# Second attention of a two-block cross-attention kernel: last product on tiles of 128 rows, probabilities scaled before they are transposed; in the first attention one context piece is emptied one place earlier

## The chip, the cores and the metric

One NeuronCore of a Trainium2 chip runs the whole program. The time is the device time of one execution in microseconds (us), as the median of several. A profile of one execution gives the instructions of each engine: PE (TensorE, with its weight loads apart as PEld), DVE (VectorE), ACT (ScalarE), POOL (GpSimd) and SP (SyncE, which here issues every transfer).

## The reference, cut to what matters

Inputs: `x` of 32 x 100 x 512 and a context of 32 x 722 x 384, all fp32. Two blocks follow one another.

```
# block 0: 16 heads of 32
q = (x @ Wq + bq); k = (ctx @ Wk + bk); v = (ctx @ Wv + bv)
attn = softmax(q*SCALE @ k.T) @ v          # per head
out = attn @ Wo + bo
h = layernorm(out)*ln_g + ln_b;  h = gelu(h @ W1 + b1)
x = x + out + h @ W2 + b2
# block 1: one head, width 512, layernorm on both sides
q = layernorm(x) @ Wq.T + bq; k, v = layernorm(ctx) @ Wk.T + bk, layernorm(ctx) @ Wv.T + bv
hidden = softmax(q @ k.T) @ v @ Wd.T + bd
result = x + hidden
```

## The kernel before, in words

The program has five parts, one after the other: folding of weights, the queries of block 0, the **first attention** (`attention_phase`), the token part (output projection, feed-forward, layer norms, and the queries of block 1), and the **second attention** (`attention1_phase`). fp32 accuracy comes from splitting operands into a high and a low half of type fp32r, made by ACT (high, a copy) and DVE (low, a subtraction); a product then takes three matmuls (`PASSES`: high-high, high-low, low-high).

Each engine runs its own list of instructions in program order, and the lists meet at semaphores. A wait in front of an instruction therefore holds everything behind it on that engine.

**First attention.** It works through 32 batches (100 queries, 722 context rows each), in software pipeline: while batch `b` is scored head by head, the keys and values of `b+1` are projected and the context of `b+2` is transposed. The order inside a batch is written out by hand in the function `batch(b)` of each engine. The names there:
- `fill(far, f)`: PE transposes a piece `f` of the context of `b+2` into a bank of PSUM (L679); `fill_hi` (ACT, L832) and `fill_lo` (DVE, L963) empty the bank into the two halves `a_cT`.
- `keys(nxt, n)`: PE projects keys (L694); `key_hi` (ACT, L839) and `key_lo` (DVE, L971) empty the bank.
- `turn(b, h)`: PE transposes the 100 x 722 probabilities of head `h` in two halves, three transposes each, into two banks (L738). `turned(b, h)` empties one half by ACT (L854) and the other by DVE (L994).
- `score` (L725), `row_max` (DVE, L986), `exp` (ACT, L863), `rows` (values' projection, L707), `values` (L756).

Four banks of PSUM, numbered 0 to 3, serve all transposes and projections. The table `PLAN` gives for each step its bank; `wait_landing` makes PE wait until the step that last used this bank has been emptied. Three entries matter here:

```
("k1", 1, 2), ("f0", 2, 3),
("p0", 0, 1), ("q0", 0, 0), ("f1", 2, 1), ("p1", 0, 3), ("q1", 0, 0), ("w3", -1, 2),
("f2", 2, 1), ("k2", 1, 3), ("p2", 0, 1), ("q2", 0, 0),
```

`f0` (the first context piece of `b+2`) lands in bank 3, and the next user of bank 3 is `p1`, the first half of head 1's transposes. So `turn(b, 1)` can start only when `fill_lo(far, 0)` is done.

**Second attention.** One head of width 512, again 32 batches. The weights of keys and values are folded into the queries and into a matrix `bw` of 384 x 512, so a batch consists on PE of, in this order: `score(b)` (18 matmuls, L1860), `fill(b+1, 0)` (transposes of the normalised context, L1848), `values(b-1)` (36 matmuls, L1883), `fill(b+1, 1)`, `turn(b)` (L1872), `final(b-1)` (9 matmuls of 512 columns, L1893: the product with `bw`), `fill(b+1, 2)`. Two banks hold the transposes of the context: `fill(b+1, k)` has to wait until DVE's `fill_lo(b+1, k-1)` (L1984) has emptied them, half by half, and the last third of `score(b+1)` has to wait for `fill_lo(b+1, 2)`.

The side work per batch: ACT runs `exp` (L1930), normalises the context two batches ahead (`context_norm`, L1697, three tiles at two places), and empties: `fill_hi` (L1925), `turned` (L1936), `values_hi` (L1942: the high half of `b_uT`, the transposed sums), `normalise` (L1949: it divides the product of `final` by the softmax sum). DVE takes the row maximum and bias (L1991, L1993), `fill_lo`, statistics of the context three batches ahead (L1664, L1674), `values_lo` (L2001), and the reciprocal of the sums (L1997). POOL computes the inverse deviations and adds the residual (`add`, L1825); SP stores the 100 x 512 result (L1798) and loads the residual rows `b_x1` (L1720). The function `all_batches` runs batches 0 to 3 and 28 to 31 as straight code and the 24 between in a loop of six rounds of four.

## Time and profile before

| | |
|---|---|
| median of 3 runs | 2817.05 us (2816.86, 2817.05, 2820.19) |
| the profiled execution | 2816.36 us |
| its span, first to last instruction | 2814.6 us |
| PE busy | 2731.1 us (97% of the span) |
| DVE busy | 1636.2 us (58%) |
| ACT busy | 1590.2 us (56%) |
| POOL busy | 289.9 us (10%) |
| share of PE in the chain that ended last | 91% |

A row of the timeline gives the start in us, the duration in us, the engine, the source line, and the operation; neighbouring instructions of one line are merged (`x9`), and square brackets give idle time of the engine just before the row and what ended it. Matmuls are pipelined, so a merged PE row ends a little after the start of the next one.

### The profile page before, as it was taken

The numbers are of one execution on the slowest core, as the hardware profiler recorded it, in microseconds if no ns is written. First come the engines' busy times: TensorE is split into PE (matmuls) and PEld (weight loads), VectorE is DVE, ScalarE is ACT, GpSimd is POOL, SyncE is SP. The second block draws the span as 40 slices with busy tenths as digits, with TensorE's granted clock in tenths as the row PEclk, the third lists the DMA queues.
The fourth block names the chain that finished last, engine by engine and source line by source line (L and its number), as shares of the span: only waits on it lengthen the run. The fifth ranks groups of instructions, "written<-read, shape, count | busy, mean of one in ns | idle before, by whom it ended". The sixth has DMA issues, their size and how long they took to land.

```text
span 2814.6 us, 62041 instructions
## 1 busy us (share of the span) xinstructions
PE 2731.1 (97%) x24324; PEld 2366.8 (84%) x24324; DVE 1636.2 (58%) x3017; ACT 1590.2 (56%) x3438; POOL 289.9 (10%) x365
## 2 busy tenths in 40 slices
PE   8989999999999999999999989999999999799999
PEld 6978888888888888888888868989898989699998
DVE  4146666666666666666666655564646463666664
ACT  2346666666666666666666653433333334477775
POOL 0000000000000000000000000313132322222222
PEclk9999999999999999999999989999999999899999
DMA  6411111111212121212121134341424241755552
GB/s 217 160 56 44 33 39 38 33 44 27 50 26 51 26 51 26 51 26 51 26 51 29 32 82 106 93 111 54 104 60 99 63 95 48 185 153 157 159 159 57
DMA packets 276225, 209.31 MB, mean 74 GB/s; under 512 B 148497, under 2 KB 243089, under 8 KB 275986
## 3 DMA queue, kind: packets, MB, share of 16 engines
q1 hardware_dynamic: 275986, 205.89, 27.5%
q8 instruction: 178, 2.92, 0.5%
q14 instruction: 61, 0.50, 0.1%
HBM read 166.44 MB, written 39.41 MB: 73 GB/s over the span
## 4 chain that ended last, share of the span: by engine, by line
PE 91%; DVE 5%; issue 2%; DMA 1%; ACT 1%; POOL 0%; SPq 0%; POOLq 0%; DVEq 0%; ACTq 0%
PE a_ps L707 14%; PE a_ps L694 14%; PE a_ps L738 11%; PE t_ring L1304 10%; PE t_acc L1310 10%; PE a_ps L725 5%; PE a_ps L756 5%; PE b_sc L1883 4%; PE b_sc L1860 3%; PE a_ps L679 2%; PE t_ring L1285 2%; PE b_ff L1893 2%; PE b_tp L1848 2%; PE q_pq L424 2%; PE t_ring L1356 1%
## 5 line engine op out<-in xcount | busy, mean ns | idle before, releaser
L986 DVE TENSOR_REDUCE a_nmax<-a_ps 100x1 f32<-100x722 f32 x512 | 459.5, 903 | 116.1 <-PE a_ps L725 116.1
L994 DVE COPY a_pT<-a_ps 128x300 f32<-128x300 f32 x512 | 238.9, 467 | 386.0 <-PE a_ps L738 384.9
L863 ACT ACTIVATE a_pr<-a_ps,a_nmax 100x722 f32<-100x722 f32 x512 | 440.0, 860 | 23.5 <-DVE a_nmax L986 18.0
L707 PE MATMUL a_ps<-wv_hl,a_cT 128*128 128x512 f32 (+1 forms) x1728 | 436.7, 400 | 0.0
L738 PE MATMUL a_ps<-ident,a_pr 100*128 100x100 f32 (+1 forms) x3072 | 365.4, 255 | 18.2 <-DVE a_cT L963 14.1
L707 PEld LDWEIGHTS a_ps<-wv_hl,a_cT 128*128 128x128 f32 (+1 forms) x1728 | 304.0, 182 | 71.3 <-issue 0.2
L738 PEld LDWEIGHTS a_ps<-ident,a_pr 100*128 100x128 f32 (+1 forms) x3072 | 287.7, 139 | 87.5 <-issue 75.4
L854 ACT ACTIVATE a_pT<-a_ps 128x300 f32<-128x300 f32 x512 | 215.6, 421 | 198.7 <-PE a_ps L738 192.6
L1304 PE MATMUL t_ring<-t_zT,t_w 128*128 128x320 f32 x1920 | 295.8, 309 | 6.1 <-DVE t_zT L1466 6.1
L1304 PEld LDWEIGHTS t_ring<-t_zT,t_w 128*128 128x128 f32 x1920 | 289.3, 189 | 12.6 <-issue 7.2
L1310 PE MATMUL t_acc<-t_w,t_h_hl 128*128 128x512 f32 x1200 | 285.7, 390 | 0.0
L1500 DVE TENSOR_TENSOR t_h_hl<-t_h,t_h_hl 128x320 fp32r<-128x320 f32 x160 | 105.2, 658 | 293.8 <-ACT t_h_hl L1397 293.6
L1310 PEld LDWEIGHTS t_acc<-t_w,t_h_hl 128*128 128x128 f32 x1200 | 221.8, 188 | 42.5
L1394 ACT ACTIVATE t_h<-t_ring,t_b 128x320 f32<-128x320 f32 x160 | 84.6, 529 | 294.5 <-PE t_ring L1304 293.8
L694 PE MATMUL a_ps<-a_cT,wk_turned 128*128 128x362 f32 x1152 | 222.3, 337 | 0.0
L694 PE MATMUL a_ps<-a_cT,wk_hl 128*128 128x362 f32 x1152 | 214.8, 335 | 1.4 <-ACT a_vn L846 0.8
L1579 POOL TENSOR_TENSOR t_zn<-t_zn,t_rb 128x640 f32<-128x640 f32 x20 | 32.6, 1658 | 1763.4 <-DMA t_rb<-denominators 1763.4
L694 PEld LDWEIGHTS a_ps<-a_cT,wk_hl 128*128 128x128 f32 x1152 | 193.3, 191 | 5.1 <-issue 1.2
L725 PE MATMUL a_ps<-a_kt,a_qn 32*100 32x362 f32 x3072 | 192.3, 352 | 4.1 <-ACT a_pr L863 4.1
L694 PEld LDWEIGHTS a_ps<-a_cT,wk_turned 128*128 128x128 f32 x1152 | 187.2, 189 | 0.3 <-issue 0.2
L756 PE MATMUL a_ps<-a_pT,a_vn 128*32 128x100 f32 (+1 forms) x6144 | 161.4, 254 | 1.4 <-DVE a_pT L994 1.4
L756 PEld LDWEIGHTS a_ps<-a_pT,a_vn 128*32 128x32 f32 (+1 forms) x6144 | 132.8, 111 | 33.7 <-issue 23.2
(155 smaller groups left out, 3785.6 us busy)
## 6 DMA issues: line engine op xcount, KB each, us to landing
cn<-in_ctx_dram SPq DMA_DIRECT2D x48, 960.0 KB
t_w_raw<-in_L_xattn_W_dram SPq DMA_DIRECT2D x96, 256.0 KB, 2.8
b_cn<-in_ctx_dram SPq DMA_DIRECT2D x16, 960.0 KB
folded_queries<-t_wide SPq DMA_DIRECT2D x10, 960.0 KB, 5.6
b_tq<-folded_queries SPq DMA_DIRECT2D x64, 150.0 KB
xn<-in_x_dram SPq DMA_DIRECT2D x8, 800.0 KB
queries<-q_q SPq DMA_DIRECT2D x8, 800.0 KB, 4.5
a_qn<-queries SPq DMA_DIRECT2D x32, 200.0 KB, 5.4
```

What stands on the lines that cost most here:

```text
L694: last = nc.tensor.matmul(out[:, 0:SW], w[:, x, k, P * c:P * (c + 1)], cT[b.par][:, y, k, m0:m0 + SW], start=(k, x, y) == (0, HI, HI), sto ...
L707: last = nc.tensor.matmul(out[0:rows_of(t), :], cT[b.par][:, x, k, P * t:P * t + rows_of(t)], keep.wv_hl[:, y, k, :], start=(k, x, y) == ( ...
L725: last = nc.tensor.matmul(ps[0:N, at0:at0 + SW], qn[b.par][r:r + DH, half, x, c, :], kt[b.par][r:r + DH, y, c, half, :], start=(x, y) == ( ...
L738: last = nc.tensor.transpose(turned_half(h, n)[0:rows_of(t), at0:at0 + N], pr[:, h % 4, P * t:P * t + rows_of(t)], keep.ident[0:N, 0:N])
L756: last = nc.tensor.matmul(av[DH * j:DH * (j + 1), :], vn[b.par][0:rows_of(t), t, DH * h:DH * (h + 1)], pT[0:rows_of(t), q % 2, j, t, :], s ...
L854: nc.scalar.activation(pT[:, (h // 4) % 2, h % 4, TB:MT, :], turned_half(h, 1)[:, 0:AV].rearrange("p (t n) -> p t n", n=N), ACT.Copy).then ...
L863: nc.scalar.activation(pr[:, h % 4, :].rearrange("n (c m) -> n c m", c=2), scores(h % 2), ACT.Exp, bias=nmax[:, b.par, h:h + 1], accum_out ...
L986: nc.vector.tensor_reduce(nmax[:, b.par, h:h + 1], scores(h % 2), AX.XY, ALU.max, negate=True).then_inc(max_ready, 1)
L994: nc.vector.tensor_copy(pT[:, (h // 4) % 2, h % 4, 0:TB, :], turned_half(h, 0)[:, 0:AV].rearrange("p (t n) -> p t n", n=N)).then_inc(pT_re ...
L1304: ins = nc.tensor.matmul(out[:, 0:HALF], w1[:, j % 2, x, k, :], zT[:, y, k, HALF * half:HALF * (half + 1)], start=(k, x, y) == (0, HI, HI) ...
L1310: ins = nc.tensor.matmul(acc[i][:, 0:D], tile(h_hl[:, j % 2, x, :], i), w2[:, y, j, :], start=(j, x, y) == (0, HI, HI), stop=(j, x, y) == ...
L1883: last = nc.tensor.matmul(uu[:, N * k:N * (k + 1)], xk[b.slot][0:rows_of(t), t, P * k:P * (k + 1)], pT[0:rows_of(t), b.par, t, :], start=t ...
```

## The change

In the first attention two lists change by one place. ACT copies the high half of context piece 0 before it empties its half of head 0's transposes, and DVE subtracts the low half of that piece before the low half of key piece 1. PE's list is as before.

In the second attention, four things change:
- `final` runs once for 128 rows of the output, over batch boundaries: 3200 rows are 25 tiles (`finished(b)` says which tiles are complete with batch `b`). `b_uT` becomes a ring of 512 columns; a batch whose 100 columns cross the end of the ring is copied in two pieces (`pieces`, batches 5, 10, 15, 20, 25, 30). Batches 0, 4, 9, 13, 18, 22 and 27 complete no tile, so the batch behind each of them runs without `final`.
- The probabilities are scaled by the reciprocal of their sum on DVE, before PE transposes them; `turn` waits for that (`pr_scaled`).
- DVE adds the residual to the product of `final` straight from PSUM (`output`); ACT's `normalise`, the tile `b_y` and POOL's `add` are gone. Loads of the residual and stores of the result go by 128 rows.
- The loop of `all_batches` is gone: all 32 batches are straight code. Buffers move to other places of SBUF.

```diff
@@ ACT, first attention, batch
+                fill_hi(far, 0)
                 turned(b, 0)
-                fill_hi(far, 0)
@@ DVE, first attention, batch
                 turned(b, 0)
+                fill_lo(far, 0)
                 key_lo(nxt, 1)
 
-                fill_lo(far, 0)
                 row_max(b, 2)
@@ second attention
         def all_batches(eng, batch):
-            for slot in range(4):
-                batch(QuadBatch(0, slot), first=slot == 0)
-            with eng.Fori(1, B // 4 - 1) as quad:
-                for slot in range(4):
-                    batch(QuadBatch(quad, slot))
-            for slot in range(4):
-                batch(QuadBatch(B // 4 - 1, slot), last=slot == 3)
+            for n in range(B):
+                batch(QuadBatch(n // 4, n % 4), first=n == 0, last=n == B - 1)
+        def finished(b):
+            return range(N * b.n // P, N * (b.n + 1) // P)
...
+        def rows_over(b):
+            return (N * (b.n + 1) - 1 - URING) // P + 1
@@ POOL
-            def add(b):
...
-                nc.gpsimd.tensor_tensor(out[:, b.par, :], y[:, b.par, :], x1[:, b.slot, :], ALU.add).then_inc(out_ready, 1)
@@ PE
             def turn(b):
-                pe.wait_ge(exp_done, b.n + 1)
+                pe.wait_ge(pr_scaled, b.n + 1)
...
             def final(b):
-                pe.wait_ge(b_loaded, 16)
-                pe.wait_ge(uT_lo, b.n + 1)
-                wait(pe, y_ready, b.n)
...
+                for j in finished(b):
+                    pe.wait_ge(b_loaded, 16)
+                    pe.wait_ge(uT_lo, pieces_through(b))
+                    wait(pe, out_ready, j)
+                    at0 = P * j % URING
+                    for k in range(TC):
+                        for x, y_ in PASSES:
+                            last = nc.tensor.matmul(ff[:, 0:E], uT[:, x, k, at0:at0 + P], bw[:, y_, k, :],
...
@@ ACT
             def values_hi(b):
                 act.wait_ge(values_done, b.n + 1)
-                wait(act, final_done, b.n - 1)
-                nc.scalar.activation(uT[:, b.par, HI, :], uu[:, 0:TC * N], ACT.Copy).then_inc(uT_hi, 1)
-            def normalise(b):
...
-                nc.scalar.activation(y[:, b.par, :], ff[0:N, 0:E], ACT.Copy, scale=inv[:, b.par:b.par + 1]).then_inc(y_ready, 1)
+                if rows_over(b) > 0:
+                    act.wait_ge(final_done, rows_over(b))
+                for n0, at0, width in pieces(b):
+                    nc.scalar.activation(uT[:, HI, :, at0:at0 + width],
+                                         uu[:, 0:TC * N].rearrange("p (k n) -> p k n", n=N)[:, :, n0:n0 + width],
+                                         ACT.Copy).then_inc(uT_hi, 1)
@@ DVE
-            def inverse(b):
...
+            def normalise(b):
+                p = slice(b.par, b.par + 1)
+                dve.wait_ge(exp_done, b.n + 1)
+                nc.vector.reciprocal(inv[:, p], sums[:, p]).then_inc(inv_ready, 1)
+                dve.wait_ge(inv_ready, b.n + 1)
+                nc.vector.tensor_scalar(pr[:, b.par, :], pr[:, b.par, :], inv[:, p], None, ALU.mult).then_inc(pr_scaled, 1)
+            def output(b):
+                for j in finished(b):
+                    dve.wait_ge(final_done, j + 1)
+                    dve.wait_ge(x1_loaded[j % 4], (j // 4 + 1) * 16)
+                    wait(dve, out_stored[j % 2], j // 2 * 16)
+                    nc.vector.tensor_tensor(out[:, j % 2, :], ff[:, 0:E], x1[:, j % 4, :], ALU.add).then_inc(out_ready, 1)
@@ DVE, batch
                     context_stats(nc, dve, d, keep, b.after(3), range(0, TB))
+                normalise(b)
                 if not first:
                     values_lo(b.after(-1))
...
                     combine_stats(nc, dve, d, keep, b.after(3))
-                inverse(b)
+                if not first:
+                    output(b.after(-1))
```

How the lists read. DVE in the first attention, from the row maximum of head 1 to that of head 2 (`a_cT` is context, `a_kt` keys, `a_pT` turned probabilities), before:

```order
L963 TENSOR_TENSOR a_cT<-a_ps,a_cT 128x338
L971 SCALAR_TENSOR_TENSOR a_kt<-a_ps,bk,a_kt 128x362
L994 COPY a_pT<-a_ps 128x300
L971 SCALAR_TENSOR_TENSOR a_kt<-a_ps,bk,a_kt 128x362
L963 TENSOR_TENSOR a_cT<-a_ps,a_cT 128x384
L986 TENSOR_REDUCE a_nmax<-a_ps 100x1
```

and with the change:

```order
L963 TENSOR_TENSOR a_cT<-a_ps,a_cT 128x338
L971 SCALAR_TENSOR_TENSOR a_kt<-a_ps,bk,a_kt 128x362
L994 COPY a_pT<-a_ps 128x300
L963 TENSOR_TENSOR a_cT<-a_ps,a_cT 128x384
L971 SCALAR_TENSOR_TENSOR a_kt<-a_ps,bk,a_kt 128x362
L986 TENSOR_REDUCE a_nmax<-a_ps 100x1
```

The context piece (384 wide) and the second key piece have changed places; the list in front of the row maximum is as long as before.

PE in the second attention, batch 1 from its turn of the probabilities to the scores of batch 2, before (line numbers of the kernel before):

```order
L1872 MATMUL b_tt<-ident,b_pr 128x100 x5
L1872 MATMUL b_tt<-ident,b_pr 82x100
L1893 MATMUL b_ff<-b_bw,b_uT 100x512 x9
L1848 MATMUL b_tp<-ident,b_xk 128x128 x5
```

and with the change (L1885 is `turn`, L1861 `fill`, L1873 `score`, L1909 `final`); behind it the same place of batch 2:

```order
L1885 MATMUL b_tt<-ident,b_pr 128x100 x5
L1885 MATMUL b_tt<-ident,b_pr 82x100
L1861 MATMUL b_tp<-ident,b_xk 128x128 x5
L1861 MATMUL b_tp<-ident,b_xk 128x82
L1873 MATMUL b_sc<-b_xT,b_tq 100x362 x18
...
L1885 MATMUL b_tt<-ident,b_pr 128x100 x5
L1885 MATMUL b_tt<-ident,b_pr 82x100
L1909 MATMUL b_ff<-b_bw,b_uT 128x512 x9
L1861 MATMUL b_tp<-ident,b_xk 128x128 x5
```

Where no tile is complete the nine matmuls are gone and the transposes of the context follow the turn directly; elsewhere they stay, with 128 rows instead of 100.

DVE in the second attention, a batch with all its parts, with the change (L2010 scales the probabilities, L2022 is `values_lo`, L2017 `output`, L1994 `fill_lo`):

```order
L1668 BN_STATS b_st<-cn 128x6 x3
L2008 RECIPROCAL b_inv<-b_sums 100x1
L2010 TENSOR_SCALAR b_pr<-b_pr,b_inv 100x722
L2022 TENSOR_TENSOR b_uT<-b_sc,b_uT 128x3x100
L1994 TENSOR_TENSOR b_xT<-b_tp,b_xT 128x384
...
L1678 BN_AGGR b_mv<-b_st 82x2
L2017 TENSOR_TENSOR b_out<-b_ff,b_x 128x512
L1994 TENSOR_TENSOR b_xT<-b_tp,b_xT 128x384
```

The scaling stands between the statistics and `values_lo`, the residual between the statistics' end and the last `fill_lo`, where the reciprocal was.

## Rows read from the trace of the kernel before

**Rows 1.** The page's chain that ended last, by engine.

```profile
PE 91%; DVE 5%; issue 2%; DMA 1%; ACT 1%; POOL 0%; SPq 0%; POOLq 0%; DVEq 0%; ACTq 0%
```

**Rows 2.** Waits, first attention, 190 to 1600 us: total us, times, longest.

```profile
PE a_ps L738 <- DVE a_cT L963: 13.6, 29, 0.5
```

**Rows 3.** Timeline of batch 18 of the first attention, 1036 to 1042 us.

```profile
1036.50 0.68 PE L738 MATMUL a_ps<-ident,a_pr 100*128 100x100 f32 x6
...
1037.21 0.42 ACT L854 ACTIVATE a_pT<-a_ps 128x300 f32<-128x300 f32 x1 [0.28 <-PE a_ps L738]
1037.22 0.47 DVE L994 COPY a_pT<-a_ps 128x300 f32<-128x300 f32 x1 [1.16 <-PE a_ps L738]
1037.53 0.49 ACT L832 ACTIVATE a_cT<-a_ps 128x384 fp32r<-128x384 f32 x1
1037.60 0.58 DVE L971 SCALAR_TENSOR_TENSOR a_kt<-a_ps,bk,a_kt 128x362 fp32r<-128x362 f32 x1
...
1038.11 0.55 DVE L963 TENSOR_TENSOR a_cT<-a_ps,a_cT 128x384 fp32r<-128x384 f32 x1
...
1038.80 0.71 PE L738 MATMUL a_ps<-ident,a_pr 100*128 100x100 f32 x6 [0.47 <-DVE a_cT L963]
...
1039.85 0.46 DVE L994 COPY a_pT<-a_ps 128x300 f32<-128x300 f32 x1
...
1040.91 1.74 PE L694 MATMUL a_ps<-a_cT,wk_turned 128*128 128x362 f32 x9
```

**Rows 4.** Stretches: us, busy PE, PEld, DVE, ACT, POOL; granted clock, DMA share, GB/s.

```profile
1000.00:1047.30 47.30, 46.83 (x530) 39.09 (x529) 29.70 (x50) 31.45 (x73) 0.00 (x0) 1.00 0.16 38
2428.00:2445.00 17.00, 12.91 (x63) 11.78 (x62) 11.44 (x35) 13.12 (x25) 3.80 (x8) 0.72 0.75 140
```

**Rows 5.** Timeline of one batch of the second attention, 2610 to 2620 us.

```profile
2610.51 1.47 DVE L1664 BATCH_NORM_STATS2 b_st<-b_cn 128x6 f32<-128x384 f32 x3
...
2613.49 0.54 PEld L1872 LDWEIGHTS b_tt<-ident,b_pr 100*128 100x128 f32 x6
...
2613.59 0.47 DVE L2001 TENSOR_TENSOR b_uT<-b_sc,b_uT 128x300 fp32r<-128x300 f32 x1 [1.61 <-ACT b_uT L1942]
2613.99 0.97 DVE L1984 TENSOR_TENSOR b_xT<-b_tp,b_xT 128x384 fp32r<-128x384 f32 x2
...
2614.17 2.31 PE L1893 MATMUL b_ff<-b_bw,b_uT 128*100 128x512 f32 x9
...
2614.90 1.90 ACT L1697 ACTIVATE b_xk<-cn,b_shift,b_rs 128x384 f32<-128x384 f32 x3
...
2616.32 0.78 PE L1848 MATMUL b_tp<-ident,b_xk 128*128 128x128 f32 x6
...
2616.89 3.20 PE L1860 MATMUL b_sc<-b_xT,b_tq 128*100 128x362 f32 x18
...
2617.27 0.81 ACT L1925 ACTIVATE b_xT<-b_tp 128x384 fp32r<-128x384 f32 x2
...
2617.78 0.97 DVE L1984 TENSOR_TENSOR b_xT<-b_tp,b_xT 128x384 fp32r<-128x384 f32 x2 [0.97 <-ACT b_xT L1925]
...
2619.93 0.78 PE L1848 MATMUL b_tp<-ident,b_xk 128*128 128x128 f32 x6
```

**Rows 6.** Timeline of the program's end.

```profile
2809.59 0.69 ACT L1949 ACTIVATE b_y<-b_ff,b_inv 100x512 f32<-100x512 f32 x1 [2.92 <-PE b_ff L1893]
2810.36 1.26 POOL L1825 TENSOR_TENSOR b_out<-b_y,b_x 100x512 f32<-100x512 f32 x1 [6.07 <-ACT b_y L1949]
```

**Rows 7.** Groups by form, 2300 to 2815 us: busy us, mean ns, idle before.

```profile
L1310 PEld LDWEIGHTS t_acc<-t_w,t_h_hl 128*128 128x128 f32 x212 | 39.2, 188 | 7.5
L1480 DVE TENSOR_TENSOR t_xb<-t_acc,t_xb 128x512 f32<-128x512 f32 x5 | 3.4, 681 | 1.3 <-PE t_acc L1310 1.3
```

**Rows 8.** The instructions of one line: ns least/median/longest, first and last start.

```profile
L1462 DVE TENSOR_SCALAR t_zn<-t_xb,t_mv_q,t_rs_q x25: 514/517/1474, 1825.6 to 2401.1; 128x512 f32<-128x512 f32 x25
```

**Rows 9.** Timeline behind a round of the loop, 2625 us.

```profile
2625.86 0.25 PEld L1893 LDWEIGHTS b_ff<-b_bw,b_uT 128*100 128x100 f32 x2 [0.19 <-issue]
```

More of the change, by code:

```diff
@@ L1614, in _ @@
             x1_out(GROUPS - 1)
+URING = 4 * P
 def attention1_buffers(nc, s, d, keep):
@@ L1622, in attention1_buffers @@
     bufs = Kept()
-    bufs.pr, bufs.y = s.sb("b_pr", [N, 2, M]), s.sb("b_y", [N, 2, E])
+    bufs.pr, bufs.out = s.sb("b_pr", [N, 2, M]), s.sb("b_out", [P, 2, E])
     s.sb("b_gap0", [P, 1024])
@@ L1627, in attention1_buffers @@
     xk2 = s.sb("b_xk2", [P, MT, T])
[L1628 removed]
+    s.sb("b_gap4", [P, 4 * TC * N])
+    bufs.pT = s.sb("b_pT", [P, 2, MT, N])
     xk3 = s.sb("b_xk3", [P, MT, T])
[L1630 to L1631 removed]
+    bufs.uT = s.sb("b_uT", [P, 2, TC, URING], F32R)
+    s.sb("b_gap1", [P, 2 * E + 2600 - 2 * TC * URING])
     xT1 = s.sb("b_xT1", [P, 2, TC, M], F32R)
@@ L1732, in ahead @@
         sp.dma_start(keep.second.bw[:].bitcast(F32), keep.B_dram.rearrange("h (c p) n -> p h c n", p=P)).then_inc(keep.b_loaded, 16)
-        for b in first[0:3]:
-            self.x1(sp, b)
+        for j in range(3):
+            self.x1(sp, j)
         load_context1(sp, self.d, self.io, keep, first[3])
@@ L1795, in _, with store, stores @@
         def _(sp):
-            def store(b):
-                sp.wait_ge(out_ready, b.n + 1)
-                sp.dma_start(io.out.rearrange("b n d -> (b n) d")[bass.ds(b.n * N, N), :], out[:, b.par, :]).then_inc(out_stored[b.par], 16)
+            def store(j):
+                sp.wait_ge(out_ready, j + 1)
+                sp.dma_start(io.out.rearrange("b n d -> (b n) d")[P * j:P * (j + 1), :], out[:, j % 2, :]).then_inc(out_stored[j % 2], 16)
+            def stores(b):
+                for j in finished(b):
+                    store(j)
+                    if j + 4 < TILES:
+                        keep.second_loads.x1(sp, j + 4)
             def batch(b, first=False, last=False):
@@ L1805, in batch @@
                 if not first:
-                    store(b.after(-1))
-                if exists(b.after(3)):
-                    keep.second_loads.x1(sp, b.after(3))
+                    stores(b.after(-1))
             sp.wait_ge(keep.t_stored, 32 * groups)
@@ L1812, in _ @@
             sp.wait_ge(keep.x1_stored, 16 * groups)
+            keep.second_loads.x1(sp, 3)
             all_batches(sp, batch)
-            store(end)
+            stores(end)
             for par in range(2):
-                sp.wait_ge(out_stored[par], 16 * (B // 2))
+                sp.wait_ge(out_stored[par], 16 * ((TILES + 1 - par) // 2))
         @block.gpsimd
         def _(pool):
-            def add(b):
-                pool.wait_ge(y_ready, b.n + 1)
-                pool.wait_ge(x1_loaded[b.slot], (b.quad + 1) * 16)
-                wait(pool, out_stored[b.par], b.pair * 16)
-                nc.gpsimd.tensor_tensor(out[:, b.par, :], y[:, b.par, :], x1[:, b.slot, :], ALU.add).then_inc(out_ready, 1)
             def batch(b, first=False, last=False):
@@ L1829, in batch @@
                     context_inverse_std(nc, pool, d, keep, b.after(3))
-                if not first:
-                    add(b.after(-1))
             context_inverse_std(nc, pool, d, keep, QuadBatch(0, 2))
             all_batches(pool, batch)
-            add(end)
         @block.tensor
@@ L1879, in values @@
                     pe.wait_ge(pT_ready[n], b.n + 1)
-                wait(pe, uT_lo, b.n)
+                if b.n > 0:
+                    pe.wait_ge(uT_lo, pieces_through(b.after(-1)))
                 for k in range(TC):
@@ L1887, in final @@
             def final(b):
-                pe.wait_ge(b_loaded, 16)
-                pe.wait_ge(uT_lo, b.n + 1)
-                wait(pe, y_ready, b.n)
-                for k in range(TC):
-                    for x, y_ in PASSES:
-                        last = nc.tensor.matmul(ff[0:N, 0:E], uT[:, b.par, x, N * k:N * (k + 1)], bw[:, y_, k, :],
-                                                start=(k, x, y_) == (0, HI, HI), stop=(k, x, y_) == (TC - 1, LO, HI))
-                last.then_inc(final_done, 1)
+                for j in finished(b):
[6 more added lines that the diff above has]
+                            last = nc.tensor.matmul(ff[:, 0:E], uT[:, x, k, at0:at0 + P], bw[:, y_, k, :],
+                                                    start=(k, x, y_) == (0, HI, HI), stop=(k, x, y_) == (TC - 1, LO, HI))
+                    last.then_inc(final_done, 1)
             def batch(b, first=False, last=False):
@@ L1963, in batch @@
                     context_norm(nc, act, d, keep, b.after(2), range(TB, MT))
-                if not first:
-                    normalise(b.after(-1))
                 if not last:
@@ L1976, in _ @@
             values_hi(end)
-            normalise(end)
         @block.vector
@@ L2028, in _ @@
             values_lo(end)
+            output(end)
 def shared_pair(nc, s, weight, context, keep):
```

42 lines of the change are left out of this document (25 added, 17 removed).

## The prediction

> **What bounds the kernel.** The chain that ended last comes first: PE is 91% of it [rows 1]. So time is won only where PE has a matmul less or a wait less, and side work costs only where PE waits for it. Next the waits of the first attention: between 190 and 1600 us, 30 of its 32 batches, PE waits for exactly one thing, DVE's low half of a context piece (L963), 29 times, 13.6 us in all [rows 2]; 30 batches have a context two ahead, and so this wait. The timeline shows one [rows 3]: the transposes of head 1 start at 1038.80, 0.47 us after PE fell idle, 0.14 us after L963 ended at 1038.66. L963 stood behind a key piece (L971, 1037.60 to 1038.18). PE is otherwise never idle there: 46.83 busy of 47.30 us, and 0.47 is this wait [rows 4]. In the second attention every PE row starts before the one ahead has ended [rows 5]: no gap at all. So there the question is how many matmuls go, and whether what stood behind them is ready. At the end a short chain is exposed [rows 6]: ACT 0.69 us, POOL 1.26 us, then the last store.
>
> **First attention.** PE's list is unchanged. DVE's `fill_lo(far, 0)` can take the place of the key piece at 1037.60, if its high half is there. ACT was idle for 0.28 us before 1037.21 [rows 3], so it is free from 1036.93, and PE had gone on to the next transposes at 1036.50; the copy of 0.49 us ends at about 1037.42. DVE then ends the low half at 1037.60 + 0.55 = 1038.15, and with the same 0.14 us to PE the transposes start at 1038.29 instead of 1038.80: 0.51 us. What is late next?
> - ACT's half of head 0 moves from 1037.21 to about 1037.34; PE needs that bank only in the middle of head 1. Nothing.
> - The key piece ends at about 1038.67 instead of 1038.18. Its bank is wanted by `values(prev, 3)`, at 1038.29 + 0.65 = 1038.94. Nothing, 0.2 us in hand.
> - DVE's order up to 1040.31 is as long as before, so it does not move forward. L994 ends at 1040.31 and frees the bank of the key product at 1040.91, which would now come at 1040.40; with 0.09 to 0.14 us to PE it comes at 1040.40 to 1040.45. I take 0.05 us off.
> - The piece after that comes from PE 0.5 us earlier, and ACT's `exp` too (it waits for a row maximum that ends at 1039.46), so the rest of the batch moves along, and DVE catches up in its idle stretches (1.16 us before 1037.22 alone).
>
> That leaves 0.46 us in each of 30 batches: **-13.8 us**. Bounds: nothing, if a later wait takes it all; 0.51 x 30 = -15.3.
>
> **Second attention, PE.** Seven batches of 32 have no `final`. The nine matmuls take 2616.32 - 2614.17 = 2.15 us [rows 5], 15.0 us for seven. But that is not what is won, since what follows isn't ready 2.15 us earlier:
> - `fill(b+1, 2)` needs the banks that DVE empties from 2613.99 to 2614.96, half by half. It starts at about 2614.6, its second half at 2615.05, and the scores of the next batch at about 2615.4 instead of 2616.89.
> - Two thirds of the scores take 2/3 of 3.04 us: PE wants the last third at about 2617.4. It needs `fill_lo(2)`. ACT turns to that piece only when the three context tiles (L1697, from 2614.90 for 1.90 us) are through: 2616.75. Two copies overlapped with DVE: in the row DVE's pair ends 1.48 us after ACT's start (2617.27 to 2618.75), so now 2616.75 + 1.48 = 2618.23. PE goes on at 2618.27; before, the last third ran from 2616.89 + 2.03 = 2618.92.
>
> So a batch without `final` gains 0.65 us (2618.92 against 2618.27), not 2.15, and PE shows two new waits, about 0.4 and 0.65 us. Seven times: **-4.6 us**. Bounds: 0, and 15.0 if the stretch behind were free.
>
> The other 25 `final`s stay. Their stationary operand has 128 columns instead of 100. A weight load of 128 columns is 188 ns [rows 7]; it runs beside a matmul of 512 columns, 2.15/9 = 0.24 us apart here. Nothing added. The Trainium skill (TensorE: Matmul & The Clock Gate, "Step-by-step: what each phase is for") says that the time of a weight load scales with the column count, which speaks against the wider tile. By that rule 188 ns stood at 147 with 100 columns, and if loads and matmuls were in series, 225 x 41 ns = 9 us would come on top; the rows, with the load inside the matmul's 240 ns, say nothing does.
>
> `final` also waits for `values_lo`, which ends at 2614.06, 0.11 us before 2614.17 [rows 5]: it has no slack. Six batches copy `b_uT` in two pieces, an instruction more on ACT and one more on DVE ahead of it. Between 0 and 0.3 us each; I take 0.15, five in the stream and one in the end: **+0.8 us** and 0.15 in the end's term.
>
> **Second attention, side engines.** Each addition has a hole to go to.
> - Scaling (DVE). The statistics end at 2611.98, the reciprocal about 2612.14. For 100 x 722 from SBUF to SBUF the nearest row is L1462, 517 ns for 512 elements [rows 8]: 517 x 722/512 = 0.73 us. It ends at 2612.87, and PE sees it by 2613.0, when it loads the turn's weights at 2613.49: 0.5 us in hand. DVE was idle for 1.61 us before 2613.59, so `values_lo` isn't moved. Cost nothing; if the cover went, the turn would slip by the excess in all 32 batches. Bounds for the scaling: 0.5 us, as for 512 elements, and 1474 x 722/512 = 2.08.
> - Residual (DVE). An addition from PSUM of 512 columns is 681 ns [rows 7]. DVE was idle for 0.97 us before 2617.78, thus free from 2616.81 and with the product there at about 2616.5; it ends at 2617.49. ACT, rid of its division (0.69 us at the end [rows 6]), has the high half of the next piece by 2617.3, so `fill_lo(2)` starts at 2617.5, 0.3 us earlier than before. Nothing.
> - POOL loses its only large addition there; SP's queue has 25 stores and 25 loads in place of 32 each, and a store waits for the addition, which now comes earlier in the batch. Nothing waits for either.
>
> **Loop and end.** Behind a round of the loop PE's weight loads stand 0.19 us idle for the sequencer [rows 9], which other batches don't show. Loads run ahead of matmuls, so of 0 to 0.19 us I take 0.08, six rounds: **-0.5 us**. Straight code must be fetched, but the first attention is straight code with denser instructions, and PE doesn't wait for any. The end loses ACT 0.69 and POOL 1.26 with the pauses between them (2809.59 to 2811.62, 2.03 us) and gets DVE 0.68 us: -1.35, with the split copy **-1.2 us**.
>
> **Sum.** -13.8 - 4.6 + 0.8 - 0.5 - 1.2 = -19.3 us. The profiled execution took 2816.36 us (span 2814.6, 1.8 around it), so 2797.1; it stands 0.7 us below the median of the three runs, so a median would be 2797.8. I say **2797.5 us**. Its own range: the first attention from 11 to 15.3, the seven batches from 2.8 to 6.3, splits 0 to 1.8, together 2793.5 to 2803, and about 2.5 us either way for the stretches at half clock where one part passes into the next, whose place shifts.
>
> **Rivals.** A measurement can tell about 0.2%, 5.6 us, from no change.
> - *The seven batches pay in full.* If ACT and DVE had slack I overlook, 10 us more: 2787.5. Against it stand the three context tiles ahead of the copy [rows 5]. 7%.
> - *The wait moves on.* In the first attention the next bank is free only at 1040.40 against a wish of 1040.40 [rows 3]; if most of the 0.46 us is given back there or one step on, some 11 us less: 2808.5. For it: DVE doesn't start any sooner. Against it: after that DVE waits for PE again. 9%.
> - *The clock.* Granted was 0.72 of full speed between 2428 and 2445 us, where PE stood idle for 4 of 17 us, and 1.00 with one gap of 0.47 us in 47 [rows 4]. The new gaps in the seven batches are two within 3 us. If each pair brought half clock (1.2 instead of 2.4 GHz) to 4 us of matmuls, they would take 2 us longer, 14 us in all: 2811.5, at the edge of what can be told from no change. 3%. The Trainium skill (same page, "A second HAM failure mode: psum-queue depth-cycling") has it that short pauses of PE between groups of matmuls, when frequent, make the clock swing between its levels; one pause in 47 us at a granted 1.00 does not bear that out so far.
> - *Slower: the scaling isn't done when PE wants to turn.* Place: L2010 of the changed kernel, from 2612.14. From 1.26 us on, each us more delays PE in 32 batches; from 2.05 us on the kernel is slower by over 0.2%. L1462 once took 1474 ns [rows 8]; if DVE were held up so every time, 2.08 us, the turn would be 0.82 us late, 26 us: 2823.5. Against it: 517 is the median of 25. 3%.
> - *The change does not remove the wait or the matmuls.* The lists show both, so only an unforeseen wait as large as the gain is left: 2817. 4%.
>
> **Chances.** My forecast 74%, the rivals as given. Faster by over 0.2% 0.92, within 0.2% 0.05, slower 0.03. The range reaches from the low end of my own, widened by the clock and part of the first rival, to the near side of the second: **2790 to 2806 us**.
>
> **What would show it.** In the profile after: the wait of the turn (L738) for DVE L963 gone from 190 to 1600 us, PE busy for all but 0.1 us of a batch, and a batch of 46.8 instead of 47.3 us. In the second attention seven batches 0.65 us shorter than the others; new waits of PE for `b_xT` (L1994) of some 7 us in all, none for `b_pr`; `b_pr` at 0.6 to 0.8 us. 225 matmuls on `b_ff`. The span's last instruction on an engine is DVE's addition. It is wrong if a batch of the first attention still takes 47.1 us or more (second rival), if the seven batches are shorter by over 1.5 us (first), if the granted clock falls below 1.00 between 2450 and 2770 us (third), or if the turn waits for the scaling (fourth).

## The result and the profile after

| | before | after |
|---|---|---|
| median, us | 2816.95 (2813.05 to 2820.19, 4 runs) | 2796.95 (2793.90 to 2801.05, 4 runs) |
| ratio, 95% interval | | 0.9932 (0.9919 to 0.9944) |
| profiled execution: time, span, us | 2816.36, 2814.6 | 2801.05, 2799.2 |

The forecast was 2797.5 us, in a range from 2790 to 2806. The profiled execution of after is its slowest; the kernel run again with the experiments gave 2797.72 us (ratio 0.9938, 0.992 to 0.9957), span 2796.3 in its profile. By medians the change is 20.0 us faster in the one set of runs and 17.9 in the other, by the ratios 19.2 and 17.5.

The page of after, engines and chain [rows 1]:

```profile
PE 2722.3 (97%) x24261; PEld 2364.6 (84%) x24261; DVE 1675.4 (60%) x3080; ACT 1577.6 (56%) x3412; POOL 250.5 (9%) x333
...
PE 92%; DVE 4%; ACT 2%; issue 1%; SPq 1%; DMA 1%; DVEq 0%; POOL 0%; ACTq 0%; POOLq 0%
```

PE's share of the chain went up by a point, as it should when waits are taken away.

**First attention.** Waits of after, 190 to 1600 us, the lines that name L963 [rows 2]; no other line there has PE waiting for anything:

```profile
PEld a_ps L679 <- DVE a_cT L963: 5.6, 30, 1.2
PE a_ps L679 <- DVE a_cT L963: 1.0, 1, 1.0
```

The 29 waits of L738 are gone. What PEld shows in their place is the weight loads, which run ahead of the matmuls, standing for some 0.15 us each while PE is still at work; PE itself waits once, for 1.0 us. The same place of a batch in the timeline of after [rows 3]:

```profile
1030.25 0.68 PE L738 MATMUL a_ps<-ident,a_pr 100*128 100x100 f32 x6
...
1030.97 0.47 DVE L994 COPY a_pT<-a_ps 128x300 f32<-128x300 f32 x1 [1.16 <-PE a_ps L738]
1031.35 0.55 DVE L963 TENSOR_TENSOR a_cT<-a_ps,a_cT 128x384 fp32r<-128x384 f32 x1
...
1031.82 0.58 DVE L971 SCALAR_TENSOR_TENSOR a_kt<-a_ps,bk,a_kt 128x362 fp32r<-128x362 f32 x1
...
1032.05 0.71 PE L738 MATMUL a_ps<-ident,a_pr 100*128 100x100 f32 x6
```

From the transposes of head 0 to those of head 1 it was 2.30 us (1036.50 to 1038.80); now it is 1.80. Subtraction and key piece have changed places, and the subtraction ends at 1031.90, 0.15 us before PE goes on. It was 0.14 us before, so the subtraction is there just in time, with nothing in hand; but PE has no idle time in front of this row any more. The period of a batch went from 47.26 to 47.31 us (mean 47.29) down to 46.80 to 46.87 (mean 46.82).

Stretches of after: one batch of the first attention, then most of the second [rows 4]:

```profile
1000.00:1046.83 46.83, 46.83 (x531) 39.10 (x530) 29.69 (x50) 31.54 (x72) 0.00 (x0) 1.00 0.17 39
2450.00:2770.00 320.00, 313.40 (x2352) 295.41 (x2351) 238.71 (x652) 221.80 (x475) 50.85 (x108) 1.00 0.49 148
```

and the second of these stretches before:

```profile
2450.00:2770.00 320.00, 319.99 (x2386) 297.06 (x2385) 210.40 (x609) 234.53 (x497) 86.61 (x138) 1.00 0.52 152
```

PE is busy for 46.83 of 46.83 us of a batch. In the second attention it is idle for 6.6 of 320 us, where before it had no gap; the granted clock stays at 1.00 (2.4 GHz) through both.

**Second attention.** From one row maximum to the next a batch mostly took 11.63 to 11.65 us before, and 11.69 to 11.73 behind a round of the loop. Now it takes 11.66 to 11.69 (one 11.72), a batch in which `b_uT` is split 11.79 to 11.82, and one without `final` 11.01 to 11.03. From the second row maximum to the last, 30 batches, it was 349.54 us and is 346.37, 3.2 less. Waits of after, 2410 to 2800 us:

```profile
PE b_tp L1861 <- DVE b_xT L1994: 11.6, 11, 5.7
...
PE b_sc L1873 <- DVE b_xT L1994: 4.4, 7, 0.6
...
PE b_tt L1885 <- DVE b_pr L2010: 1.7, 1, 1.7
```

Before, the first of these lines had 3 waits and 8.3 us (L1848 there, at the start of the stage), the second didn't exist. So the change added 3.3 + 4.4 = 7.7 us of waits for `b_xT`, nearly all in the seven batches without `final`. One of these batches:

```profile
2647.86 0.68 PE L1885 MATMUL b_tt<-ident,b_pr 100*128 100x100 f32 x6
...
2648.36 0.97 DVE L1994 TENSOR_TENSOR b_xT<-b_tp,b_xT 128x384 fp32r<-128x384 f32 x2
...
2648.97 0.92 PE L1861 MATMUL b_tp<-ident,b_xk 128*128 128x128 f32 x6 [0.43 <-DVE b_xT L1994]
2649.20 1.90 ACT L1701 ACTIVATE b_xk<-cn,b_shift,b_rs 128x384 f32<-128x384 f32 x3
...
2649.69 2.21 PE L1873 MATMUL b_sc<-b_xT,b_tq 128*100 128x362 f32 x12
...
2651.00 0.81 ACT L1941 ACTIVATE b_xT<-b_tp 128x384 fp32r<-128x384 f32 x2
...
2651.51 0.97 DVE L1994 TENSOR_TENSOR b_xT<-b_tp,b_xT 128x384 fp32r<-128x384 f32 x2 [0.39 <-ACT b_xT L1941]
...
2652.54 1.23 PE L1873 MATMUL b_sc<-b_xT,b_tq 128*100 128x362 f32 x6 [0.64 <-DVE b_xT L1994]
```

Two waits, 0.43 and 0.64 us. The second is the story of [rows 5]: two thirds of the scores run, then PE stands until ACT has normalised three tiles (L1701), copied the last piece (L1941) and DVE has subtracted it (L1994). An ordinary batch, from the scaling to `final`:

```profile
2634.52 0.14 DVE L2008 RECIPROCAL b_inv<-b_sums 100x1 f32<-100x1 f32 x1
2634.70 0.60 DVE L2010 TENSOR_SCALAR b_pr<-b_pr,b_inv 100x722 f32<-100x722 f32 x1
...
2636.12 0.54 PEld L1885 LDWEIGHTS b_tt<-ident,b_pr 100*128 100x128 f32 x6
...
2636.22 0.47 DVE L2022 TENSOR_TENSOR b_uT<-b_sc,b_uT 128x300 fp32r<-128x300 f32 x1 [0.93 <-ACT b_uT L1960]
...
2636.79 2.34 PE L1909 MATMUL b_ff<-b_bw,b_uT 128*128 128x512 f32 x9
```

The scaled probabilities are ready at 2635.30, 0.82 us before the first weights of the turn are loaded. `values_lo` ends at 2636.69, 0.10 us before `final`.

**The end** [rows 6]: the span's last instruction on an engine is now DVE's.

```profile
2796.11 0.69 DVE L2017 TENSOR_TENSOR b_out<-b_ff,b_x 128x512 f32<-128x512 f32 x1 [2.49 <-PE b_ff L1909]
```

### The profile page after: what moved, and what is told of

It reads as the page before. It is cut to its first block, busy times and chain, and to the rows that moved or that the text cites. A ratio compares the mean times of both kernels' runs of the same rounds, so it can differ in the third digit from the quotient of the medians.

```text
span 2799.2 us, 60819 instructions
## 1 busy us (share of the span) xinstructions
PE 2722.3 (97%) x24261; PEld 2364.6 (84%) x24261; DVE 1675.4 (60%) x3080; ACT 1577.6 (56%) x3412; POOL 250.5 (9%) x333
## 4 chain that ended last, share of the span: by engine, by line
PE 92%; DVE 4%; ACT 2%; issue 1%; SPq 1%; DMA 1%; DVEq 0%; POOL 0%; ACTq 0%; POOLq 0%
PE a_ps L707 14%; PE a_ps L694 14%; PE a_ps L738 11%; PE t_ring L1304 10%; PE t_acc L1310 10%; PE a_ps L725 6%; PE a_ps L756 5%; PE b_sc L1897 5%; PE b_sc L1873 3%; PE a_ps L679 3%; PE t_ring L1285 2%; PE b_ff L1909 2%; PE q_pq L424 2%; PE b_tp L1861 2%; PE t_ring L1356 1%
## 5 line engine op out<-in xcount | busy, mean ns | idle before, releaser
L738 PE MATMUL a_ps<-ident,a_pr 100*128 100x100 f32 (+1 forms) x3072 | 366.0, 256 | 4.1 <-ACT a_pr L863 2.7
L738 PEld LDWEIGHTS a_ps<-ident,a_pr 100*128 100x128 f32 (+1 forms) x3072 | 288.9, 139 | 72.0 <-issue 60.6
```

Source lines behind the costliest of these rows:

```text
L738: last = nc.tensor.transpose(turned_half(h, n)[0:rows_of(t), at0:at0 + N], pr[:, h % 4, P * t:P * t + rows_of(t)], keep.ident[0:N, 0:N])
```

## The experiments

Times are medians; where only one execution was timed, the profile is what counts, since whole times of one kernel spread by up to some 10 us. "Sum" is the 30 batches of the second attention, 349.54 us before and 346.37 after.

### One part of the change alone

`a_both` is the kernel before with the two moves in the first attention alone:

```diff
@@ ACT                       @@ DVE
+fill_hi(far, 0)              turned(b, 0)
 turned(b, 0)                +fill_lo(far, 0)
-fill_hi(far, 0)              key_lo(nxt, 1)
                             -fill_lo(far, 0)
```

> The kernel before, with the two lists of the first attention changed and nothing else. Theory (the context piece's low half ended 0.5 us too late for head 1's transposes, 30 times): PE's wait for DVE L963 is gone between 190 and 1600 us, a batch takes 46.83 instead of 47.29 us, 14.0 us in 30 batches, so 14 us (0.5%) below the kernel before; the second attention keeps its 11.65 us a batch. Rival (the second attention carries the gain, the first only moves its wait): under 5 us gained here, a batch of 47.1 us or more.

Measured: 2802.2 us against 2815.47, ratio 0.9948 (0.9932 to 0.9965), 14.6 us less by the ratio and 13.3 by the medians. Period 46.83 us, sum 349.66. `b_only` is the change with these two moves undone:

> The changed kernel, with the two lists of the first attention as they were. Theory (second attention: seven batches 0.62 shorter, splits and wider tiles 0.15 and 0.04 longer, the end 1.8 shorter): 5 us below the kernel before, a batch of the first attention at 47.29 us again with its wait of 0.47. Rival (the gain is not additive, the second attention gains more where the first doesn't): 10 us or more below.

Measured: 2810.9 us, ratio 0.9985 (0.9975 to 0.9994), 4.2 us less by the ratio and 4.6 by the medians. Period 47.30, sum 346.39; the wait of L738 is there again with 13.6 us. The parts add up, 14.6 + 4.2 = 18.8 us by the ratios, though each ratio is uncertain by several us. The profiles say it more sharply: each part alone has the period (46.83) or the sum (346.39) that it has in the whole change, so neither hands the other anything. The large part of the gain is the two lines that move; the rewritten second attention is worth a quarter of it.

### One move of the two

`a_act` moves `fill_hi` alone, `a_dve` moves `fill_lo` alone (`-`/`+` as above, for one engine).

> Of the two edits of the first attention only ACT's (the high half copied before head 0's half is emptied). Theory (DVE's list holds the low half, it stands behind a key piece until 1038.11 whatever ACT does): PE's wait for L963 stays at 0.47 us in each of 30 batches, a batch stays at 47.3 us. Rival (ACT's copy was what was late): the wait falls by 0.4 us or more and a batch to 46.9.

> Of the two edits of the first attention only DVE's (the low half of the context piece before that of the key piece). Theory (both are needed: ACT's copy ends at 1038.02 when it stands behind head 0's half, so DVE now waits for it, ends at 1038.60 instead of 1038.66, and does everything behind it some 0.4 us later): DVE shows a wait for ACT L832 of about 0.35 us a batch, the transposes of head 1 gain 0.05 us, a batch takes 47.2 to 47.4 us. Rival (DVE's order alone does it): a batch of 46.85 us.

Measured: `a_act` 2819.93 us, period 47.29, the wait for L963 unchanged (13.6 us, 29 times). `a_dve` 2820.65 us, period 47.29. Both times are of one execution and lie above before's median of 2815.47; the batches of both attentions are as long as before (sums 349.72 and 349.70), so what is above lies outside them. In `a_act` 3.1 us more pass between the two attentions, in `a_dve` 4.0 us more before the first batch of the first attention is done; what lengthened these parts is open. In the waits of `a_dve`, 190 to 1600 us, stands

```profile
PE a_ps L738 <- DVE a_cT L963: 12.8, 30, 0.4
...
DVE a_cT L963 <- ACT a_cT L832: 10.9, 30, 0.4
```

and in its timeline:

```profile
1041.46 0.42 ACT L854 ACTIVATE a_pT<-a_ps 128x300 f32<-128x300 f32 x1 [0.28 <-PE a_ps L738]
...
1041.78 0.48 ACT L832 ACTIVATE a_cT<-a_ps 128x384 fp32r<-128x384 f32 x1
...
1042.30 0.56 DVE L963 TENSOR_TENSOR a_cT<-a_ps,a_cT 128x384 fp32r<-128x384 f32 x1 [0.36 <-ACT a_cT L832]
...
1043.00 0.71 PE L738 MATMUL a_ps<-ident,a_pr 100*128 100x100 f32 x6 [0.43 <-DVE a_cT L963]
```

DVE is asked for the piece early, but ACT still copies it behind its half of the transposes, so DVE stands for 0.36 us and PE for 0.43. With ACT alone the high half is early and DVE comes for it late. The wait named DVE; its cause lay in both lists, and each half of the edit by itself is worth nothing.

### Straight code

`loop_only` is the kernel before with `all_batches` written straight, as in the change:

```diff
-with eng.Fori(1, B // 4 - 1) as quad:
-    for slot in range(4):
-        batch(QuadBatch(quad, slot))
...
+for n in range(B):
+    batch(QuadBatch(n // 4, n % 4), first=n == 0, last=n == B - 1)
```

> The kernel before, with the loop of the second attention written out and nothing else. Theory (a round of the loop costs PE 0.06 to 0.08 us, fetching straight code costs nothing): the batch behind a round takes 11.64 instead of 11.70 us, the 30 batches from the second row maximum to the last 349.1 instead of 349.5 us. Rival (fetching straight code holds an engine somewhere): some batches longer than 11.7 us, the 30 batches above 350 us.

Measured: 2817.39 us, one execution, beside one of before at 2814.80; that tells nothing of 0.3 us. The batch behind a round takes 11.65 instead of 11.70, the sum is 349.33: 0.2 to 0.3 us less in all. Within these batches straight code costs nothing that shows.

### The wider tile

`cols100` is the change with 100 of the 128 rows of each tile in the last product; it leaves the other 28 rows of each tile out.

```diff
-last = nc.tensor.matmul(ff[:, 0:E], uT[:, x, k, at0:at0 + P], bw[:, y_, k, :],
+last = nc.tensor.matmul(ff[0:N, 0:E], uT[:, x, k, at0:at0 + N], bw[:, y_, k, :],
...
+nc.vector.memset(ff[:, 0:E], 0.0)      # DVE, once, ahead of the batches
```

> The changed kernel, with the last product on only 100 of the 128 rows of each tile (28 rows of every tile are left out of it). Theory (what makes an ordinary batch 11.67 to 11.68 us here against 11.63 to 11.64 before is the stationary operand of 128 instead of 100 columns): ordinary batches 11.63 to 11.65 us, the nine matmuls 2.12 to 2.15 us apart from first to the next transpose instead of 2.18. Rival (it is the change's other parts, such as the copies in three strips of 100 columns or the new order of DVE): 11.67 or more stays.

Measured: 2798.75 us; ordinary batches mostly 11.60 to 11.62 instead of 11.66 to 11.69, sum 345.09. So the 28 columns cost 1.3 us in the 23 `final`s of the sum, 0.05 to 0.06 us each. The place is `final` itself: from its first matmul to the next transposes of the context it is 2.10 to 2.13 us here (one 2.15) and 2.17 to 2.19 in the change. The instructions of `final` between 2600 and 2700 us, least/median/longest, in `cols100`:

```profile
L1909 PEld LDWEIGHTS b_ff<-b_bw,b_uT x63: 162/164/168, 2599.8 to 2682.6; 128*100 128x100 f32 x63
L1909 PE MATMUL b_ff<-b_bw,b_uT x63: 389/392/450, 2599.9 to 2682.8; 128*100 128x512 f32 x63
```

and in the change:

```profile
L1909 PEld LDWEIGHTS b_ff<-b_bw,b_uT x63: 186/188/191, 2601.6 to 2684.7; 128*128 128x128 f32 x63
L1909 PE MATMUL b_ff<-b_bw,b_uT x63: 390/396/475, 2601.6 to 2684.9; 128*128 128x512 f32 x63
```

A load is 24 ns longer and a matmul 4 ns, nine times 4 ns being 0.04 us. The loads lie beside the matmuls, and nearly all of the 24 ns are hidden. Whether the rest comes from the loads or from the matmuls is not shown, as `cols100` changes both. The Trainium skill (TensorE: Matmul & The Clock Gate, "Step-by-step: what each phase is for") lets a load's time grow with its columns, and lets the next load run during the present matmul; the rows agree with both: 164 and 188 ns for the loads, and 0.05 us of 9 x 24 = 216 ns left over on PE's path. They don't agree with a time in proportion to the columns, by which the prediction had 147 ns for 100 columns.

### More scaling than the change has

`scale_x2` scales the probabilities once more into a spare buffer before the scaling that counts, `scale_x3` twice more:

```diff
+for spare in bufs.spare:
+    nc.vector.tensor_scalar(spare[0:N, 0:M], pr[:, b.par, :], inv[:, p], None, ALU.mult)
 nc.vector.tensor_scalar(pr[:, b.par, :], pr[:, b.par, :], inv[:, p], None, ALU.mult).then_inc(pr_scaled, 1)
```

> The changed kernel, with the scaling of the probabilities done twice (once more into a spare tile ahead of the real one). Theory (PE wants the scaled probabilities 1.3 us after the scaling starts, and it takes 0.60 us, so one more fits): the 30 batches take 346.4 us as in the changed kernel, no wait of PE for b_pr from the second batch on. Rival (the scaling stands on the path already, or delays the low half of the sums behind it): 0.3 us or more a batch, 355 us or more.

> The changed kernel, with the scaling done three times. Theory (three end 1.62 us after the first starts, 0.3 us behind PE's wish, and nothing else gives): a wait of PE for b_pr of about 0.3 us in each batch, ordinary batches 11.9 to 12.0 us, the 30 batches 354 to 356 us. Rival (slack is larger, since the turn can slide under other waits): under 348 us.

Measured: `scale_x2` 2798.76 us, sum 346.38, ordinary batches 11.67: nothing, and PE waits for `b_pr` in the first batch only. `scale_x3` 2799.58 us, sum 349.57, 3.2 us more than the change: ordinary batches 11.74 to 11.78, those without `final` 11.23 to 11.26 (the first 11.48), those with a split 11.79 to 11.82 as in the change. Its wait:

```profile
PEld b_tt L1885 <- DVE b_pr L2012: 9.3, 30, 2.8
```

and its timeline, an ordinary batch:

```profile
2632.10 1.10 DVE L2011 TENSOR_SCALAR b_gap<-b_pr,b_inv 100x722 f32<-100x722 f32 x2
...
2633.12 0.59 DVE L2012 TENSOR_SCALAR b_pr<-b_pr,b_inv 100x722 f32<-100x722 f32 x1
...
2633.76 0.73 PE L1885 MATMUL b_tt<-ident,b_pr 100*128 100x100 f32 x6
...
2634.28 2.34 PE L1909 MATMUL b_ff<-b_bw,b_uT 128*128 128x512 f32 x9
```

Three scalings end 1.61 us after their start, and the turn's loads are 0.21 us late for it; so the cover ends at about 1.61 - 0.21 = 1.40 us of scaling, as far as one size behind it can tell. That is why 1.1 us in `scale_x2` costs nothing and 0.60 in the change has 0.8 to spare. But the 0.21 us do not pass on whole. In the change the turn's matmuls start 0.60 us ahead of `final` (2636.19 to 2636.79), here 0.52 (2633.76 to 2634.28). Where nothing is waited for behind a turn it is 0.51 (2480.46 to 2480.97 in `early_all` below). So in the change `final` comes 0.09 us late, for `values_lo`, and a turn that comes later eats into that. An ordinary batch pays 0.09 us, one without `final` the full 0.23. Both sizes I had put down for this kernel missed: mine was too dear, the rival's too cheap.

### Where the nine matmuls of the seven batches went

Four kernels on one chip; before took 2815.59 us there. The first is the change once more:

> The change itself once more beside the three new orders on the same chip: 2794 to 2801 us, batches without final 11.02 us, ratio 0.992 to 0.9945. A difference of the three to this kernel is then read on one chip.

Measured: 2797.72 us, 11.01 to 11.03 us, sum 346.39. The other three reorder the seven batches without `final` (`early`). `early_act` lets ACT copy the last piece ahead of its tiles for the next context, `early_both` also lets DVE subtract it ahead of its statistics:

```diff
@@ ACT, and likewise DVE with fill_lo ahead of context_stats
+early = not first and not last and len(finished(b.after(-1))) == 0
+if early:
+    for k in range(2, TC):
+        fill_hi(b.after(1), k)
 if exists(b.after(2)):
     context_norm(nc, act, d, keep, b.after(2), range(TB, MT))
-if not last:
+if not last and not early:
     for k in range(2, TC):
```

> The change, and in the seven batches without a final ScalarE copies the last piece of the turned context ahead of its share of the next context's normalising, where the change has it behind. The first theory: the waits of 0.43 and 0.64 us for the subtraction of that piece come from ScalarE's order; the second of them goes and such a batch takes 10.5 to 10.7 us instead of 11.02, about 3 us less in all. The rival: VectorE, which subtracts that piece behind its own share of the next context's sums, is the limit; the batches stay within 0.1 us of 11.02 and the row of waits then names VectorE's own work.

> The same order on both engines: copy and subtraction of the last piece ahead of the next context's share on ScalarE and on VectorE. The theory that the waits for the turned context are what keeps the seven batches from the full 2.1 us of the nine removed columns of work: the wait of 0.64 us behind the scores goes, that of 0.43 us ahead of the last turn stays, and such a batch takes 10.3 to 10.5 us, some 4 us less in all than the change (ratio to the kernel before about 0.992 instead of 0.9932). The rival: the next batch's normalised context becomes late in place of it, and batches behind these grow by as much as they win.

Measured: `early_act` 2794.53 us (one execution), the seven batches 10.51 to 10.53 us, sum 342.87; PE's wait behind the scores is gone from the list, and a wait of the weight loads is left (3.2 us, 7 times). `early_both` 2792.97 us (2791.04 to 2795.98), ratio 0.992 (0.9904 to 0.9937); batches 10.14 to 10.16 (one of the seven 10.31), below the 10.3 to 10.5 expected, sum 340.29. Its interval still overlaps that of the change, so the gain over the change is read from the batches. ACT's order was one limit and DVE's the other: 0.50 and 0.37 us. Together that is 0.87 us for a wait of 0.64. The two rows of the scores in the change say where the rest is: from 2649.69 to 2652.54 + 1.23 = 2653.77 they take 4.08 us, and in one piece they take 3.21, in `early_both`:

```profile
2484.24 0.93 PE L1861 MATMUL b_tp<-ident,b_xk 128*128 128x128 f32 x6 [0.43 <-DVE b_xT L1998]
...
2484.97 3.21 PE L1873 MATMUL b_sc<-b_xT,b_tq 128*100 128x362 f32 x18
```

A wait inside a run of matmuls costs its idle time and, here, 0.23 us more. Most of this is the tail of the matmul ahead of the wait: at the pace of the whole run twelve matmuls take 2/3 of 3.04 us, 2.03, and their row is 2.21 us long; the other 0.18 us would lie under the next matmul. The ends of matmuls are modelled in a profile, so the parting into idle time and tail is rough, the 0.87 us is not.

`early_all` takes away the first wait as well. PE transposes the second piece of the next context ahead of the last third of the values, and ACT and DVE empty it ahead of the values:

```diff
@@ PE
-values(b.after(-1))
+values(b.after(-1), range(TC - 1) if early else None)
 fill(b.after(1), 1)
+if early:
+    values(b.after(-1), range(TC - 1, TC))
@@ ACT, and likewise DVE with fill_lo and values_lo
+if early:
+    fill_hi(b.after(1), 1)
 values_hi(b.after(-1))
-if not last:
+if not last and not early:
     fill_hi(b.after(1), 1)
```

> Beside the order of early_both, the second piece of the context is turned ahead of the last third of the values in these seven batches, and copied and subtracted ahead of the values. The theory: both waits go, and a batch without final takes 9.6 to 10.0 us, so the seven give back up to 1.0 to 1.4 us each, 7 to 10 us against the change (ratio about 0.990). The rival: with TensorE's work short, the chain from row max through exponentials, normalising and the turn back is the next limit, waits of TensorE for the scaled probabilities or the copied values take the place of those removed, and the batch stays above 10.3 us.

Measured: 2784.49 us (2782.84 to 2786.19), ratio 0.9887 (0.9871 to 0.9904). The interval lies wholly below the change's on the same chip (0.992 to 0.9957), by medians 13.2 us, by the batches 11.1. The seven batches take 9.64 to 9.68 us, and each batch behind them 0.2 us less as well (11.45 to 11.59); sum 335.26, 11.1 us less. One of the seven:

```profile
2478.48 0.79 PE L1861 MATMUL b_tp<-ident,b_xk 128*128 128x128 f32 x6
...
2480.46 0.68 PE L1885 MATMUL b_tt<-ident,b_pr 100*128 100x100 f32 x6
...
2480.97 0.79 PE L1861 MATMUL b_tp<-ident,b_xk 128*128 128x128 f32 x6
...
2481.55 3.21 PE L1873 MATMUL b_sc<-b_xT,b_tq 128*100 128x362 f32 x18
...
2484.60 0.49 DVE L1678 BATCH_NORM_AGGREGATE b_mv<-b_st 128x2 f32<-128x6 f32 x6
2485.02 0.87 DVE L2013 TENSOR_REDUCE b_nmax<-b_sc 100x1 f32<-100x722 f32 x1
```

No row of PE here carries a wait. DVE comes to the row maximum at 2485.02, 0.26 us after the scores end (2481.55 + 3.21), since its statistics run until then. That delays the head of the chain which the rival names, but PE waits for nothing in that chain, and in the batch behind the interval is shorter by as much. Two batches together, one without `final` and the next, take 21.1 us where two ordinary ones of the change take 23.36: the nine matmuls' 2.2 us are now won whole. PE's busy time between 2450 and 2770 us:

```profile
2450.00:2770.00 320.00, 319.75 (x2432) 305.56 (x2431) 241.00 (x652) 223.19 (x477) 49.70 (x106) 1.00 0.49 149
```

## Where the prediction was right, and where it was not

- **What bounds the kernel.** PE did; both parts of the gain are a wait and matmuls taken from it. Shown by `a_both` and `b_only`.
- **First attention, -13.8 us.** The period fell by 0.47 us, 14.1 in 30 batches, and `a_both` won 14.6. The turn came 0.50 us sooner where 0.51 was put down, and 0.03 us were lost behind it where 0.05 was held back for the next bank. The chain of reasoning, that ACT has the piece ready in time and that the key piece has slack, is confirmed from both sides: without ACT's move DVE waits, without DVE's nothing changes.
- **Seven batches, -4.6 us.** They are 0.65 us shorter than the others, as was said, and 0.62 shorter than in the kernel before, 4.3 us in all, with waits of 0.43 and 0.64 us where 0.4 and 0.65 were put down. (The end of the three context tiles was read as 2616.75; 2614.90 + 1.90 is 2616.80, which makes the 0.65 a 0.60.) The cause given, what stands ahead of the copy on ACT, was half of it: DVE's statistics stand ahead of the subtraction in the same way, and taking ACT's away wins 0.50 of 0.87 us.
- **Wider tile, 0: this step failed.** "Nothing added" was read from a load of 188 ns inside a matmul's 240. The runs show 0.05 to 0.06 us a tile, 1.3 us in all: a load that fits inside a matmul's time doesn't show that the wider operand is free. The 9 us of loads and matmuls in series are much farther off, and the 147 ns that the rule of proportion gave for a load of 100 columns were 164.
- **Splits, +0.8 us.** Five batches of the stream are 0.13 us longer than their neighbours in the change, 0.14 in `cols100`; 0.15 was put down. It lies where it was looked for: from the turn to `final` it is 0.72 us there and 0.60 elsewhere. The lack of slack ahead of `final` was read rightly, and `scale_x3` shows it a second time.
- **Scaling, 0.** Right, as `scale_x2` shows. The duration was 0.60 us, not 0.73, because it was scaled in proportion from 512 elements; 210 elements more cost 79 ns, not 212. The Trainium skill (VectorE: DVE Perf Modes, "The TRN2 errata — SBUF-src ops pay a fixed extra latency per instruction") has it that a fixed part of such an instruction weighs less the larger the operand, and the two rows, 517 and 596 ns, fit that, though L1462 differs in more than its size (two scalars, 128 rows). The price if the cover goes was too high: 1 us for each us in 32 batches was said, 0.09 of 0.21 us in an ordinary batch and the whole in one without `final` was measured. The cover ends at about 1.40 us, not 1.26. In the first batch, where nothing covers it, the turn does wait for it, 1.7 us against 0.9 for the exponentials before; "none for `b_pr`" overlooked that.
- **Loop, -0.5 us.** `loop_only` shows 0.2 to 0.3, that is 0.05 us a round rather than 0.08.
- **End, -1.2 us.** From the last row maximum to the end of the span it was 19.7 us and is 18.0: -1.7. The instructions were sized rightly; the last store ends 2.4 us after DVE's addition, where it ended 2.98 after POOL's. I counted the instructions on the engines and not what follows them.
- **Sum.** With the measured sizes: -14.1 - 3.2 (the 30 batches) - 1.7 = -19.0 us, against -19.3. That it comes so near is luck: the tile (+1.3), the loop and the seven batches (+0.5 together) came out dearer; the first attention (-0.3), the splits (-0.1) and the end (-0.5) cheaper, and ordinary batches are, but for the wider tile, 0.02 to 0.03 us shorter than before (11.61 in `cols100` against 11.64), which no term names. Without it the forecast would still have been within 2 us.
- **Clock.** It stayed at 1.00 from 2450 to 2770 us with two waits in each of the seven batches; the third rival is out for waits this short. What did move is the place of the stretches at half clock (1.2 GHz) between the parts. The profile of after shows, for 1600 to 1690 us,

```profile
1600.00:1690.00 90.00, 76.34 (x836) 59.75 (x835) 50.50 (x80) 47.85 (x107) 7.65 (x9) 0.83 0.38 83
```

and the same kernel in `after_again`:

```profile
1600.00:1690.00 90.00, 74.80 (x854) 58.83 (x853) 53.88 (x86) 48.16 (x109) 9.30 (x11) 0.91 0.40 85
```

The last batch of the first attention takes 39.61 us in the one and 35.77 in the other, with the same instructions. The two spans differ by 2.9 us (2799.2 and 2796.3), so this batch accounts for all of that. In the fourteen profiles of this case it takes 35.8 to 39.9 us, whatever the kernel. The two executions near 2794 us were not profiled; their mean granted clock was 0.987 against 0.984 in the one of 2801 us, which points the same way. The 2.5 us either way of the prediction were rather too few: the eight executions of this kernel that were timed lie between 2793.9 and 2802.5 us. What decides where such a stretch falls wasn't tried and stays open.

## What to carry to other kernels

A row of waits names the last link. Before moving a step, look at every engine that must act on the same data: two lists lay behind this wait of 0.47 us; either one moved alone gave nothing, both together half a per cent of the kernel's time.

When matmuls are removed, the time is paid out only as far as what stands behind them is ready; ask of each buffer behind the gap which engine fills it and what that engine does first. Here 0.65 of 2.2 us came by itself, and the rest lay in the order of a few steps, with no work taken out: `early_all`, at 2784.5 us, beats both kernels.

## What was not expected of the hardware

- A weight load of 128 columns instead of 100 beside matmuls of 512 columns: 188 against 164 ns. It fits inside the matmul, and yet nine pairs of load and matmul take 0.05 to 0.06 us longer.
- A wait of 0.64 us inside 18 matmuls made them 0.87 us longer.
- 100 x 722 fp32 scaled from SBUF to SBUF on DVE: 596 ns, from 595 to 598 over 32.
- The store's end came 0.6 us sooner behind DVE's addition than behind POOL's (from the engine's end to the span's 2.36 to 2.46 us in nine profiles, against 2.95 to 3.03 in five). Tile and store are 128 rows instead of 100 at the same time as the engine is another, and no run parts the two.
